# Attention scores grouped by the shape of their products, and feed-forward tiles begun before the last projection

## What was changed

`scores_t` takes four key heads together. The twelve wide products of four heads fill three groups, and the sixteen narrow ones fill the fourth; the count of products, of groups and of exponents stays. `values` reads the probabilities from their new places. In the feed-forward part `up(3)` goes ahead of the last `project_out`; the transposed third input of the feed-forward part has a bank of its own, so the first `turn` waits for the second and no longer for the third; and the row maxima of the last four inputs, one reduction over four tiles before, become four reductions, one after each of the steps 4 to 7.

```diff
@@ -182,6 +182,7 @@
         bank_q = psum[:, 6, :]
         bank_k = psum[:, 7, :]
         bank_tr_b = bank_tr.bitcast(BF16)
+        bank_xq = [bank_k, bank_k, bank_tr, bank_pv]
@@ -503,37 +504,44 @@
                 wait(pe, exp_done, 8 * t + grp - 1)
                 out = bank_t[grp % 2]
                 rows = slice(0, ALL_ROWS)
-                head_a = 2 * (grp // 2)
+                first = 4 * (grp // 4)
                 def queries(hk, i):
                     return q_tile(rows, t, hk, i)
-                def main(hk, i, at):
-                    return pe.matmul(out[:, at:at + P], k_row(rows, t, hk)[:, UNIT * (i - 1):UNIT * (i + 1)], queries(hk, i),
-                                     start=True, stop=True)
-
-                if grp % 2 == 0:
-                    for n, i in enumerate((1, 2, 3)):
-                        main(head_a, i, P * n)
-                    main(head_a + 1, 1, 3 * P).then_inc(st_done, 1)
+
+                if grp % 4 < 3:
+                    for n in range(4):
+                        hk, i = first + (4 * (grp % 4) + n) // 3, 1 + (4 * (grp % 4) + n) % 3
+                        mm = pe.matmul(out[:, P * n:P * n + P], k_row(rows, t, hk)[:, UNIT * (i - 1):UNIT * (i + 1)],
+                                       queries(hk, i), start=True, stop=True)
                 else:
-                    main(head_a + 1, 2, 0)
-                    main(head_a + 1, 3, P)
-                    for e in range(2):
-                        for src in range(2):
-                            at, hk = 64 * e + 32 * src, head_a + e
-                            pe.matmul(out[at:at + 32, 2 * P:3 * P], k_row(rows, t, hk)[:, BLK * src:BLK * src + BLK],
-                                      queries(hk, 0), start=True, stop=True, tile_position=(0, at))
-                    for quad in range(4):
-                        hk, i = head_a + quad % 2, 2 + quad // 2
-                        left = LEFT[i - 2]
-                        mm = pe.matmul(out[32 * quad:32 * quad + 32, 3 * P:4 * P], k_row(rows, t, hk)[:, left:left + BLK],
-                                       queries(hk, i), start=True, stop=True, tile_position=(0, 32 * quad))
-                    mm.then_inc(st_done, 1)
-
-
-            PIECES = [(0, 0, 1, 0), (0, 1, 2, 0), (0, 2, 3, 0), (0, 3, 1, 1), (1, 0, 2, 1), (1, 1, 3, 1),
-                      (1, 2, 0, 2), (1, 3, 2, 3), (1, 3, 3, 4)]
+                    for two in range(2):
+                        for e in range(2):
+                            for src in range(2):
+                                at, hk = 64 * e + 32 * src, first + 2 * two + e
+                                pe.matmul(out[at:at + 32, P * two:P * two + P],
+                                          k_row(rows, t, hk)[:, BLK * src:BLK * src + BLK], queries(hk, 0),
+                                          start=True, stop=True, tile_position=(0, at))
+                    for two in range(2):
+                        for quad in range(4):
+                            hk, i = first + 2 * two + quad % 2, 2 + quad // 2
+                            left = LEFT[i - 2]
+                            mm = pe.matmul(out[32 * quad:32 * quad + 32, P * (2 + two):P * (3 + two)],
+                                           k_row(rows, t, hk)[:, left:left + BLK], queries(hk, i), start=True, stop=True,
+                                           tile_position=(0, 32 * quad))
+                mm.then_inc(st_done, 1)
+
+
+
+            PIECES = [(1, 0), (2, 0), (3, 0), (1, 1), (2, 1), (3, 1), (0, 2), (2, 3), (3, 4)]
+
+            def place(c, i, kind):
+
+                if kind < 2:
+                    n = 3 * (2 * (c % 2) + kind) + i - 1
+                    return 4 * (c // 2) + n // 4, n % 4
+                return 4 * (c // 2) + 3, c % 2 + (2 if kind > 2 else 0)
             def values(n, t):
                 par_v, b = t // 2 % 2, t % 2
@@ -544,9 +552,10 @@
                         pe.wait_ge(w_ms, 1)
                     wait(pe, x1_ready, t)
-                grp, col, i, kind = PIECES[n]
+                i, kind = PIECES[n]
                 for c in range(4):
-                    mov = probs[:, b, 2 * c + grp, P * col:P * col + P].rearrange("p (g q) -> p g q", g=G)
+                    grp, col = place(c, i, kind)
+                    mov = probs[:, b, grp, P * col:P * col + P].rearrange("p (g q) -> p g q", g=G)
                     if kind < 2:
                         sta = v_main[:, par_v, b, i - 1, 2 * c + kind, :]
                     else:
@@ -616,6 +625,7 @@
                             transpose_xq(2)
                         if at == (NPAIR + 2, 0) and k == 9:
                             turn(0, 0)
+                            up(3, 1)
                             project_out(pv)
                         if at == (2, 0) and k == 3:
@@ -646,9 +656,11 @@
                 pe.wait_ge(xq_ready, g + 1)
                 pe.wait_ge(v_out, NPAIR)
                 wait(pe, xq_t_out, g)
+                if g == 2:
+                    pe.wait_ge(nm_t_out, NB)
                 if g == 3:
                     pe.wait_ge(x1_ready, NB)
-                dst = (bank_k if g < 3 else bank_pv).bitcast(BF16)
+                dst = bank_xq[g].bitcast(BF16)
                 for a in range(8):
                     mm = pe.transpose(dst[:, P * a:P * a + P], xq[:, a // 2, P * (a % 2):P * (a % 2) + P], ident_b[:])
                 mm.then_inc(xq_trans, 1)
@@ -677,7 +689,7 @@
                 wait(pe, h_round, n + 1)
                 if n == 0:
-                    pe.wait_ge(xq_t_out, 3)
+                    pe.wait_ge(xq_t_out, 2)
                 wait(pe, h_t_out, n)
                 for f in range(8):
                     mm = pe.transpose(psum[:, 6 + f // 4, P * (f % 4):P * (f % 4) + P], h_rnd[:, n % 4, P * f:P * f + P], ident[:])
@@ -686,7 +698,7 @@
             def down(n, slot):
                 if n == 0:
-                    pe.wait_ge(nm_t_out, NB)
+                    pe.wait_ge(xq_t_out, 3)
                 wait(pe, h_t_out, n + 1)
                 wait(pe, y_ready, n)
                 for f in range(8):
@@ -695,7 +707,7 @@
             def step(i):
                 for lag, stage in ((0, up), (2, turn), (3, down)):
-                    if 0 <= i - lag < NB:
+                    if 0 <= i - lag < NB and (stage, i) != (up, 3):
                         stage(i - lag, (i - lag) % 2)
             def extra(i):
@@ -867,8 +879,7 @@
             def xq_t_from_bank(g):
                 act.wait_ge(xq_trans, g + 1)
                 nc.scalar.activation(xq_t[:, 4 * g:4 * g + 4].rearrange("p n k t -> p (n k t)"),
-                                     (bank_k if g < 3 else bank_pv).bitcast(BF16),
-                                     ACT.Copy).then_inc(xq_t_out, 1)
+                                     bank_xq[g].bitcast(BF16), ACT.Copy).then_inc(xq_t_out, 1)
@@ -1005,8 +1016,10 @@
                 for n in range(4 * g + first, 4 * g + last):
                     ins = nc.gpsimd.tensor_scalar(xn2[:, n % 4, :], x_all[:, n, :], mv2[:, n, 0:1], rstd2[:, n:n + 1],
                                                   ALU.subtract, ALU.mult)
-                if last == 4:
+                if g < 3:
                     ins.then_inc(xn2_ready, 1)
+                else:
+                    ins.then_inc(xn2_tile, 1)
             def round_xn2(g):
                 pool.wait_ge(xq_scale, g + 1)
@@ -1286,6 +1299,20 @@
                 dve.wait_ge(xn2_ready, g + 1)
                 dve.wait_ge(w_scale, 1)
                 nc.vector.tensor_reduce(ffn_s[:, 0, n], xn2[:], AX.X, ALU.max, apply_absolute_value=True).then_inc(xq_step, 1)
+                scales_of(g)
+
+            def last_largest(n):
+
+
+                dve.wait_ge(xn2_tile, n - NB + 5)
+                ins = nc.vector.tensor_reduce(ffn_s[:, 0, n:n + 1], xn2[:, n % 4, :], AX.X, ALU.max, apply_absolute_value=True)
+                if n == NB - 1:
+                    ins.then_inc(xq_step, 1)
+                    scales_of(3)
+
+            def scales_of(g):
+
+                n = slice(4 * g, 4 * g + 4)
                 dve.wait_ge(xq_step, 2 * g + 1)
                 nc.vector.tensor_scalar(ffn_s[:, 0, n], ffn_s[:, 0, n], Q_EPS, 1.0 / 127.0, ALU.max, ALU.mult).then_inc(
                     xq_step, 1)
@@ -1346,8 +1373,8 @@
                                         ALU.mult).then_inc(h_undo, 1)
             def extra(i):
-                if i == 7:
-                    floor_of(3)
+                if 4 <= i < 8:
+                    last_largest(NB - 8 + i)
                 if i == 8:
                     xq_of(3)
```

More of the change, by code:

```diff
@@ L226, in xattn_ffn @@
         (w_sq, w_sum, w_ms, w_rms, w_scale, w_scaled, w_clamped, w_rounded, w_trans, w_trans_out, ln2_step, ln2_factor,
-         xn2_ready, xq_step, xq_scale, xn2_round, xq_ready, xq_trans, xq_t_out,
+         xn2_tile, xn2_ready, xq_step, xq_scale, xn2_round, xq_ready, xq_trans, xq_t_out,
```

(2 more changed lines are left out.)

## The program it belongs to

```python
def _attend(q, k, v):                       # per head, T = 128, D = 8
    rel = pos[None, :] - pos[:, None]
    bias = concatenate([slopes * rel, slopes * rel])
    ssm_mask = (-rel >= 0) & (-rel < 64)    # first source: window of 64
    att_mask = (-rel >= 0) & (-rel < 32)    # second source: window of 32
    scores = einsum('bhqd,bhkd->bhqk', q, k) / sqrt(D) + bias
    wei = softmax(where(mask, scores, -inf))
    return einsum('bhqk,bhkd->bhqd', wei, v)

q = heads(concatenate([ctx, xn]) @ Wq, 32)  # xn = layernorm(x)
k, v = heads(xn @ Wk, 8), heads(xn @ Wv, 8)
ssm_k, ssm_v = heads(ctx @ Wsk, 8), heads(ctx @ Wsv, 8)
x = x + attend(q, [ssm_k, k], [ssm_v, v]) @ Wo

def _bitlinear(x, w):                       # round x to 8 bits by its row's largest, w to -1, 0, 1
    ...
x = x + _bitlinear(gelu(_bitlinear(layernorm(x), w1)), w2)
```

## Baseline

| | before |
|---|---|
| median of three runs | 326.34 us (325.86 to 327.35) |
| the profiled execution, and its span in the profile | 326.87 us, 325.0 us |
| TensorE matmul busy | 259.2 us (80%) |
| VectorE busy | 231.7 us (71%) |
| ScalarE busy | 184.0 us (57%) |
| GpSimd busy | 129.3 us (40%) |
| chain that ended last | PE 42%, DVE 24%, DMA 13%, ACT 12% |
| ScalarE idle ahead of the exponents, released by wide products of `scores_t` | 39.8 us |

### One profiled run, no edit

How to read it: one execution, slowest core, us unless ns; L and a number is a source line. 1 busy time by engine, 2 the same in 40 slices (tenths; PEclk the granted TensorE clock), 3 DMA queues, 4 the chain that set the end, 5 groups by cost and what they waited for, 6 DMA issues and landing times.

```text
span 325.0 us, 8585 instructions
## 1 busy us (share of the span) xinstructions
PE 259.2 (80%) x3356; PEld 192.1 (59%) x3362; DVE 231.7 (71%) x681; ACT 184.0 (57%) x296; POOL 129.3 (40%) x215
## 2 busy tenths in 40 slices
PE   0673749789789699889979978997787887998994
PEld 0552527567566476566657657665555655676773
DVE  5271764849667967876786698778899865879771
ACT  3160562788376537645663763763444657675872
POOL 8401306734203350710350170059638531785440
PEclk9998765987999999999999999999799989999998
DMA  8946995956551421341153034015100000011112
GB/s 244 220 132 168 329 227 143 272 120 180 151 133 37 134 76 42 83 135 47 30 142 94 5 100 130 3 43 146 46 8 6 2 3 2 16 50 33 50 48 67
DMA packets 25656, 31.70 MB, mean 98 GB/s; under 512 B 3120, under 2 KB 21808, under 8 KB 25136
## 3 DMA queue, kind: packets, MB, share of 16 engines
q1 hardware_dynamic: 24512, 30.16, 34.2%
q10 hardware_dynamic: 1104, 0.98, 1.0%
HBM read 16.79 MB, written 3.15 MB: 61 GB/s over the span
## 4 chain that ended last, share of the span: by engine, by line
PE 42%; DVE 24%; DMA 13%; ACT 12%; issue 4%; SPq 3%; POOL 1%; ACTq 1%; DVEq 0%; POOLq 0%
PE psum L450 7%; DMA q_aug<-nm_rows 7%; PE psum L555 6%; DVE neg_max L1096 5%; ACT probs L774 4%; PE psum L463 4%; PE psum L512 4%; DMA q_aug<-in_L_ffn_w_dram 3%; PE psum L671 3%; DVE neg_max L1094 3%; PE psum L693 3%; PE psum L439 2%; PE psum L683 2%; ACT q_split L735 2%; PE psum L564 2%
## 5 line engine op out<-in xcount | busy, mean ns | idle before, releaser
L774 ACT ACTIVATE probs<-psum 128x512 f32<-128x512 f32 x128 | 71.4, 596 | 57.6 <-PE psum L512 39.8
L1094 DVE TENSOR_REDUCE neg_max<-psum 128x3 f32<-128x192 f32 x128 | 44.5, 348 | 40.4 <-PE psum L488 39.7
L1096 DVE TENSOR_REDUCE neg_max<-psum 128x2 f32<-128x320 f32 x128 | 61.3, 479 | 0.0
L962 POOL TENSOR_TENSOR q_split<-wq_both,q_split 64x1024 bf16<-64x1024 f32 x7 | 14.9, 2124 | 101.8 <-ACT q_split L747 101.8
L512 PE MATMUL psum<-q_aug,k_aug 121*128 121x128 bf16 x384 | 42.9, 227 | 11.8 <-DMA q_aug<-nm_rows 5.1
L512 PEld LDWEIGHTS psum<-q_aug,k_aug 121*128 121x128 bf16 x384 | 26.9, 101 | 25.6 <-ACT probs L774 11.8
L483 PE MATMUL psum<-k_aug,q_aug 118*128 118x64 bf16 x128 | 26.1, 204 | 15.3 <-DVE neg_max L1096 8.3
L450 PE MATMUL psum<-act_t,wq_both 128*128 128x256 f32 x128 | 34.1, 407 | 3.1 <-ACT act_t L728 2.5
L488 PE MATMUL psum<-k_aug,q_aug 118*128 118x160 bf16 x128 | 31.0, 243 | 0.0
L486 PE MATMUL psum<-k_aug,q_aug 118*128 118x160 bf16 x128 | 31.0, 243 | 0.0
L483 PEld LDWEIGHTS psum<-k_aug,q_aug 118*128 118x128 bf16 x128 | 13.0, 102 | 27.3 <-DVE neg_max L1096 13.7
(11 more groups left out here) (122 smaller groups left out, 555.8 us busy)
## 6 DMA issues: line engine op xcount, KB each, us to landing
q_aug<-q_split SPq DMA_DIRECT2D x48, 128.0 KB
k_aug<-k_split SPq DMA_DIRECT2D x48, 92.0 KB
q_aug<-in_q_const_dram SPq DMA_DIRECT2D x3, 1280.0 KB, 10.9
k_aug<-in_k_const_dram SPq DMA_DIRECT2D x3, 920.0 KB, 14.4
ctx_in<-in_ctx_dram SPq DMA_DIRECT2D x8, 256.0 KB, 3.8
q_aug<-in_L_ffn_w_dram SPq DMA_DIRECT2D x2, 1024.0 KB, 9.8
out_dram<-k_aug SPq DMA_DIRECT2D x16, 128.0 KB, 1.7
v_stage<-v_scratch SPq DMA_DIRECT2D x8, 192.0 KB
```

The costliest lines, as they stand in the source:

```text
L774: nc.scalar.activation(probs[:, t % 2, grp, :], bank_t[grp % 2], ACT.Exp).then_inc(exp_done, 1)
L1094: nc.vector.tensor_reduce(neg_max[:, 0:3, hk:hk + 1], bank[:, 0:192].rearrange("p (a b) -> p a b", a=3), AX.X, ALU.max, negate=True)
L1096: nc.vector.tensor_reduce(neg_max[:, 3:5, hk:hk + 1], bank[:, 192:512].rearrange("p (a b) -> p a b", a=2), AX.X, ALU.max, negate=True).the ...
```

## Timing with the edit

New time over old: 0.9884, so faster.

The changed kernel takes 322.91 us (median of 20 runs, 319.63 to 327.18) against 326.80 us before (20 runs, 324.24 to 331.49): a ratio of 0.9884, with a 95% interval of 0.9857 to 0.9911, or 3.8 us (2.9 to 4.7). On the chip of a later comparison it was 0.9910 (0.9869 to 0.9951). The profiled execution took 322.88 us, with a span of 320.9 us. Ratios leave disturbed executions out, which the medians hold, so the two can differ by some tenths of a per cent.

The account below looks back on a forecast made before the run. The prediction took TensorE as the busiest engine, holding the chain of waits in each pair's first block. Gains of 2.8 + 0.9 + 0.9 = 4.6 us, less a little, gave 322.0 us, range 319.3 to 325.0 us.

Parts of the forecast that it names:

- fewer passages in attention: Steady part of attention: passages halved from four to two in a block, 0.37 us a pair, about 2.8 us over the pairs.
- the tile moved ahead of the last projection: Feed-forward part: up(3) leaves the chain, since TensorE waits for the last quotients just before; 0.86 us.
- the split reduction: Feed-forward part, VectorE's chain: of the joint reduction of 1.14 us about a quarter stays, 0.85 us less.
- a passage and back: TensorE in attention: going from wide to narrow products and back costs about 0.11 + 0.11 = 0.22 us.
- Per pair: Steady part of attention: the chain sheds 0.37 us in each pair of blocks.
- a full passage up to the fourth group: First block of a pair: up to the fourth group the chain sheds one full passage, 0.22 us.
- about 0.15 us at the last: First block, after the exponent releasing the last group: two further narrow fours replace two wide products, about 0.15 us less.
- the second block: Second block of a pair: the chain ends on VectorE's row maxima and their splitting, so TensorE's saving stays hidden.

Follow-up runs that it names:

- the halves alone: Against the kernel before: only the new grouping of the transposed scores, 324.43 us, ratio 0.9953; only the feed-forward edits, 326.33 us, ratio 0.9977.

## Review

### Why the prediction was right, and where its terms were off

The forecast was 322.0 us, in a range of 319.3 to 325.0 us; measured were 322.91 us. It was a sum of three gains: 2.8 us from fewer passages in attention (a passage is the change of TensorE from products on all 128 columns, the wide ones, to products on 32 columns, the narrow ones, and back), 0.86 us from the tile moved ahead of the last projection, 0.85 us from the split reduction. The direction and the mechanism were right, and the terms of the sum were each too large.

**The main cause is the halved number of passages between wide and narrow products.** With the grouping alone the kernel took 324.43 us against 326.11 us. The steady part, three pairs from block 6 to 12, gets shorter by 0.98 us, and with the whole change by 1.00 us; with the feed-forward edits alone it stays (82.97 us against 82.96 us). TensorE's busy time over these six blocks falls by 2.86 us, 0.24 us for each of the two passages saved in a block. With four passages added in a block and nothing else changed, TensorE's busy time grows by 5.59 us (0.23 us a passage), the three pairs by 2.00 us, and the kernel by 2.2% to 334.48 us. Both ways about 35% of TensorE's time reaches the end. The prediction had read 0.22 us for a passage and back from the chain of waits, and that was right. The Trainium skill, in "TensorEngine Tiling (Array Packing)", section "Key Properties", says that changing the tiling mode drains TensorE. The trace agrees that a change costs time, 0.10 to 0.11 us on each side of a narrow run; that a drain is the reason, no run here shows.

**Per pair: 0.37 us forecast, 0.33 us measured.** The prediction looked for the gain in the first block of a pair alone, a full passage up to the fourth group (0.22 us) and about 0.15 us at the last. Measured were 0.22 us and 0.10 us: the last group now begins with the entry into narrow products behind ScalarE's exponent, at 0.30 us for eight of them, where the same eight take 0.23 us right behind wide ones. In the second block VectorE's maxima hold the chain, and TensorE's freed time there is hidden, as forecast.

**The step that failed was to take that gain for all pairs, 2.8 us** (0.37 us for seven and a half of the eight). The traces show it from block 3 to block 12 only: 1.41 us after, 1.39 us with the grouping alone. In the drain, blocks 12 to 15, where the pipeline empties, the change does nothing that can be seen: the kernel with the old grouping and the new feed-forward part needs 33.72 us there, the full change 33.68 us, both at the full clock. The 35.27 us of the trace before belong to that execution: the clock was granted at 0.90 and 0.96 for two of the three blocks, and TensorE waited 1.94 us for the transfer of block 12's maxima, against 1.21 us with the feed-forward edits alone. From block 12 to 13, the kernel before and then the feed-forward edits alone (stretch; busy time of PE, PEld, DVE, ACT and POOL; granted clock, share of DMA, GB/s):

```profile
221.92:233.27 11.35, 8.26 (x159) 5.90 (x158) 9.32 (x29) 4.60 (x9) 8.09 (x11) 0.90 0.38 102
```

```profile
223.22:233.50 10.28, 7.83 (x160) 5.55 (x159) 9.07 (x29) 4.67 (x9) 8.23 (x11) 1.00 0.37 106
```

A kernel with the new grouping took 34.57 us for the drain in another profile (the one with the later normalisation, clock 0.86 from block 12 to 13), so this stretch scatters with either grouping. What stands ahead of block 3 varies between executions (94.96 us and 96.27 us for the same changed kernel), more than the gain looked for, so a gain there is not shown.

**The tile taken from behind the last projection was put at 0.86 us; it brought 0.28 us.** It did leave TensorE's queue there, but the prediction treated TensorE as the only limit behind the projection. With this edit alone the rounding of tile 3 still comes 9.16 us after that of tile 0, as before, since GpSimd waits for the last block's moments, makes four factors and normalises tile 12 first; GpSimd had little lead over TensorE. In the kernel before, TensorE's transposes of tile 3 started 0.35 us after the end of that rounding, and with the tile moved they wait 0.15 us for it. Putting that normalisation one tile later brought the rounding 1.35 us forward but lengthened the eight tiles by 0.43 us, because VectorE then waited 1.2 us for the normalisation: the slack is short on three engines at once. The bank for the third input, which the sum put at nothing, did bring nothing: TensorE's wait of 1.91 us before the first transposes became one of 1.26 us, but the last projection behind them waits for VectorE's quotients and starts 3.58 us after the first rounding with and without it.

**The four reductions were put at 0.85 us; they brought 0.65 us.** One takes 0.34 us where the prediction put a quarter of 1.14 us, 0.29 us, and the small step behind it, on four numbers in each partition, takes 0.33 us where it took 0.17 us; why, no run shows. Before and after:

```profile
294.32 0.17 DVE L1290 TENSOR_SCALAR ffn_s<-ffn_s 128x4 f32<-128x4 f32 x1
```

```profile
290.66 0.33 DVE L1317 TENSOR_SCALAR ffn_s<-ffn_s 128x4 f32<-128x4 f32 x1
```

Together the stretches that can be laid to the change come to 1.41 + 0.28 + 0.65 = 2.3 us, half of the 4.6 us that were forecast. The kernel gained 3.8 us (2.9 to 4.7) in the first comparison and 2.9 us (1.6 to 4.3) in the second, made later; the halves alone gained 1.5 us (0.3 to 2.7) and 0.8 us (-0.6 to 2.1) at their ratios. The second comparison and the halves agree with 2.3 us, the first asks for at least 0.6 us more. No trace shows where that would lie, and it stays open. Falls of the clock may have a part in it: from block 4 to 5 the old grouping takes 13.48 us at the full clock and 15.01 us at 0.89, the new one 13.25 and 14.79 us (at 0.88), and the few traces cannot tell how often the timed executions had such a fall. That the forecast came so close is in part luck: its terms add up to twice what the traces show.

The two profiled executions differ by 4.1 us in span, and that sum is no proof either: 1.59 us of it are the drain, slow before by its fall of the clock and its longer wait, and 0.52 us lie behind rounding 8, where the kernel before waited 3.81 us for one output store; the kernel with only the grouping, whose feed-forward part is that of before, takes 25.00 us there, like the full change (25.01 us).

### What to carry to other kernels

Where products on the whole array alternate with products on a quarter of its columns, count the passages between them and not only the products: here the grouping by shape left the number of products, groups and buffers as it was. Of the freed time count only what lies in stretches that this engine ends; here about a third. Before counting a moved piece of work as a gain, look for the second engine that arrives just behind, and lay two traces side by side at common events, with a third to tell what belongs to one execution only.

### What the runs showed of the hardware

A passage costs 0.10 to 0.11 us on entry and as much on return, and the line that issues the narrow products makes no difference: behind their like, four more narrow ones took 0.06 us, behind a wide one 0.17 us.

Falls of TensorE's granted clock to the lower level, 1.2 GHz, scatter between executions and move single stretches by 1.5 us. From block 15 to the rounding of tile 0 the kernel before has 16.57 us with a clock of 0.90 (stretch; busy time of the engines; clock, DMA):

```profile
257.19:273.76 16.57, 13.81 (x242) 9.48 (x236) 9.26 (x25) 10.81 (x16) 5.70 (x9) 0.90 0.01 3
```

and the full change, in its second profile, at the full clock 14.98 us:

```profile
253.36:268.34 14.98, 13.13 (x258) 9.07 (x256) 9.25 (x25) 10.81 (x16) 5.70 (x9) 1.00 0.02 4
```

The feed-forward edits alone, with the scores as before, had no fall there and took 15.05 us; the first profile of the full change, with a fall of 3.4 us there, took 16.50 us. In the 7.3 us ahead of that fall TensorE was busy for 4.82 us, and in the same part of the second profile for 5.68 us. Such a stretch moves by 1.5 us with the clock, more than any single term of this change.

Not every fall costs that. In the second profile the clock fell before this stretch, from block 14 to 15, to 0.86 on the mean; that part took 11.85 us, as in the first profile with 11.84 us at the full clock. VectorE is busy for 11.16 us of it, and GpSimd's normalisation makes up 41% of the chain of waits there.
